# A two-layer decoder on eight cores: zero operands for the filler products on TensorE, and none in two of the pauses

## The diff under test

The fillers read a new tile of zeros, `NOUGHT`, as both operands; before, they read the selectors `SELQ`, which hold ones on a few diagonals and zeros elsewhere. Shape and type stay (128x128 stationary, 128x512 moving, bf16). The 20 fillers at the end of narrow full attention, in front of the first experts, go, with two of TensorE's waits between them; so do the 24 of the `finish` behind the first experts, in front of wide self-attention (`source` is "x" there). 91 fillers stay.

```diff
--- before.py
+++ after.py
@@ -93,6 +93,7 @@
         self.SELQ = self.sb("SELQ", [P, NPART, H, HROWS], BF16)
         self.SELK = self.sb("SELK", [P, NPART, H, HROWS], BF16)
         self.MAXCOL = self.sb("MAXCOL", [P, 1], F32)
+        self.NOUGHT = self.sb("NOUGHT", [P, S], BF16)
 
         self.ps_s = ctx.enter_context(nc.psum_tensor("ps_s", [P, 4, 512], F32))
         self.ps_t = ctx.enter_context(nc.psum_tensor("ps_t", [P, 2, 512], F32))
@@ -160,6 +161,7 @@
                 nc.gpsimd.memset(c.SELK[:, :, :, :], 0.0)
                 nc.gpsimd.memset(c.CTT[:, KC:], 0.0)
                 nc.gpsimd.memset(c.neghalf[:, :], -0.5)
+                nc.gpsimd.memset(c.NOUGHT[:, :], 0.0)
                 make_line(pool)
 
             @block.tensor
@@ -311,8 +313,7 @@
 
 
     for _ in range(n):
-        c.nc.tensor.matmul(bank, c.SELQ[:, 0, 0:2, :].rearrange("p h r -> p (h r)"),
-                           c.SELQ[:, 0, 0:8, :].rearrange("p h r -> p (h r)"), start=True, stop=True)
+        c.nc.tensor.matmul(bank, c.NOUGHT[:, 0:P], c.NOUGHT[:, :], start=True, stop=True)
 
 
 def head_rows(j):
@@ -1294,13 +1295,7 @@
                 keep_clock(c, c.ps_t[:, 1, :], 3)
                 turn_context()
                 output()
-                keep_clock(c, c.ps_s[:, 0, :], 7)
-                pe.wait_ge(s_stat, QT)
-                keep_clock(c, c.ps_s[:, 0, :], 4)
-                pe.wait_ge(s_stats, 1)
-                keep_clock(c, c.ps_s[:, 0, :], 5)
                 back()
-                keep_clock(c, c.ps_f[:, :], 4)
 
             @block.scalar
             def _(act):
@@ -1521,10 +1516,11 @@
                         pe.wait_ge(s_ct, i + 1)
                         nc.tensor.matmul(OUT_BANKS[i], CT[:, i, :], WO[:, :], start=True, stop=True).then_inc(s_o, 1)
                 if out is None:
-                    keep_clock(c, c.ps_s[:, 0, :], 6 if source == "ctx" else 4)
-                    pe.wait_ge(s_stats, 1)
-                    keep_clock(c, c.ps_s[:, 0, :], 4)
-                    if norms == 2:
+                    if source == "ctx":
+                        keep_clock(c, c.ps_s[:, 0, :], 6)
+                        pe.wait_ge(s_stats, 1)
+                        keep_clock(c, c.ps_s[:, 0, :], 4)
+                    if source == "ctx" and norms == 2:
                         pe.wait_ge(s_rstd, 1)
                         keep_clock(c, c.ps_s[:, 0, :], 4)
                         pe.wait_ge(s_rstd, 2)
@@ -1534,7 +1530,8 @@
                     for i in range(QT):
                         pe.wait_ge(s_n, i + 1)
                         nc.tensor.transpose(CT_BANKS[i], (X if WB is None else R2)[:, i, :], c.ident[:, :]).then_inc(s_t2, 1)
-                    keep_clock(c, c.ps_f[:, :], 4)
+                    if source == "ctx":
+                        keep_clock(c, c.ps_f[:, :], 4)
 
             @block.scalar
             def _(act):
```

## The computation

```python
x = _layernorm(x + _L0_attn_ref(x, ...))              # 16 heads of 8, causal
x = _layernorm(x + _L0_xattn_ref(x, ctx_1024, ...))   # 16 heads of 8, one key and value head
x = _layernorm(x + _L0_ffn_ref(x, ...))               # h = x + attention(ln1(x)); h + experts(ln2(h)), 8 experts, 512 wide
x = _layernorm(x + _L1_attn_ref(x, ...))              # 16 heads of 64, over layer_norm(x)
x = _layernorm(x + _L1_xattn_ref(x, ctx_1024, ...))   # 16 heads of 64
x = _layernorm(x + _L1_ffn_ref(x, ...))               # 8 experts and a shared one, 256 wide
```

## Where the time went without the edit

| | |
|---|---|
| time, median of 3 runs | 459.5 us (458.97 to 463.14) |
| profiled execution: its time, the slowest core's span | 459.2 us, 457.4 us |
| spans of the eight cores | 453.9 to 457.4 us |
| mean granted TensorE clock | 0.915 to 0.923 |
| TensorE matmuls busy | 410.0 us, 90% of the span |
| VectorE, ScalarE, GpSimd busy | 256.6, 225.9, 71.0 us |
| filler products (L314), all stages | 135 |

### Profiler output for the unedited kernel

The page is one execution under the profiler, slowest core; times in us unless marked ns, Lnnn a source line. Parts: engine busy times, 40 slices in busy tenths (PEclk is TensorE's granted clock), DMA queues, the critical chain, the costliest instruction groups (busy, mean ns, idle before and its releaser), DMA issues. The chain is left out here.

```text
span 457.4 us, 6789 instructions; the slowest of 8 cores (453.9 to 457.4 us)
## 1 busy us (share of the span) xinstructions
PE 410.0 (90%) x2374; PEld 231.9 (51%) x2374; DVE 256.6 (56%) x780; ACT 225.9 (49%) x472; POOL 71.0 (16%) x84
## 2 busy tenths in 40 slices
PE   5899998799798988887999999969999999887995
PEld 3455554335443721121347767734555656636694
DVE  4876774457657688870361321353856656146554
ACT  3487896278534547678363242203755565014521
POOL 6000000430160000000179800032000000014100
PEclk9999999999999989999998888868888888899999
DMA  3520000089200000000050000004600000000000
GB/s 63 93 16 0 1 2 1 0 213 258 85 2 0 2 1 3 0 4 1 1 181 4 0 0 2 0 1 131 179 1 1 0 1 1 0 1 1 1 1 11
DMA packets 26267, 14.48 MB, mean 32 GB/s; under 512 B 10925, under 2 KB 24314, under 8 KB 26234
## 3 DMA queue, kind: packets, MB, share of 16 engines
q1 hardware_dynamic: 25802, 13.86, 12.2%
q10 hardware_dynamic: 432, 0.20, 0.2%
HBM read 13.79 MB, written 0.13 MB: 30 GB/s over the span
## 5 line engine op out<-in xcount | busy, mean ns | idle before, releaser
L1379 DVE TENSOR_REDUCE c_NM<-ps_s 128x1 f32<-128x512 f32 x64 | 40.9, 685 | 9.3 <-PE ps_s L1190 9.1
L2286 PEld LDWEIGHTS ps_t<-expert_weights,f_HT 128*128 128x128 f32 x256 | 35.4, 223 | 4.2 <-issue 4.2
L2286 PE MATMUL ps_t<-expert_weights,f_HT 128*128 128x128 f32 x256 | 35.3, 307 | 0.0
L617 DVE CUSTOM_DVE_ANT_0 a_PR<-ps_s,a_TAB 128x128 f32<-128x128 f32 (+1 forms) x64 | 28.8, 488 | 11.6 <-PE ps_s L475 11.1
L2345 DVE SCALAR_TENSOR_TENSOR X<-ps_t,GATE,X 128x128 f32<-128x128 f32 x32 | 9.0, 345 | 44.2 <-PE ps_t L2286 44.2
L554 ACT ACTIVATE a_PR<-a_PR,a_NM 128x128 f32<-128x128 f32 (+1 forms) x64 | 31.4, 553 | 2.1 <-DVE a_NM L623 2.1
L2321 ACT ACTIVATE f_HT<-ps_s,small_L_ffn_b 128x512 f32<-128x512 f32 x26 | 17.5, 687 | 29.2 <-PE ps_s L2260 29.2
L1842 ACT ACTIVATE d_PT<-ps_t 128x512 f32<-128x512 f32 x32 | 18.8, 591 | 21.7 <-PE ps_t L1742 21.1
L2398 POOL TENSOR_SCALAR BH<-DIST 128x640 f32<-128x640 f32 x16 | 29.1, 1826 | 0.7
L2260 PE MATMUL ps_s<-XT,expert_weights 128*128 128x512 f32 x52 | 28.5, 684 | 0.0
L1317 ACT ACTIVATE c_PT<-ps_t 128x512 f32<-128x512 f32 x42 | 23.8, 600 | 8.4 <-PE ps_t L1208 7.1
(11 more groups left out here) (423 smaller groups left out, 786.5 us busy)
## 6 DMA issues: line engine op xcount, KB each, us to landing
expert_weights<-in_L_ffn_w SPq DMA_DIRECT2D x16, 256.0 KB, 5.9
expert_weights<-in_L_ffn_w SPq DMA_DIRECT2D x24, 128.0 KB, 3.2
small_L_ffn_b<-in_L_ffn_b SPq DMA_DIRECT2D x1, 512.0 KB, 7.8
e_Wk<-in_L_xattn_Wk SPq DMA_DIRECT2D x1, 512.0 KB, 4.8
e_Wv<-in_L_xattn_Wv SPq DMA_DIRECT2D x1, 512.0 KB, 6.4
e_Wq<-in_L_xattn_Wq SPq DMA_DIRECT2D x1, 512.0 KB, 7.4
e_Wo<-in_L_xattn_Wo SPq DMA_DIRECT2D x1, 512.0 KB, 8.7
d_Wq<-in_L_attn_Wq SPq DMA_DIRECT2D x1, 512.0 KB, 5.3
```

The source lines that it names most:

```text
L617: rel.inc(nc.vector.tensor_tensor_reduce(out=PR[:, n % (LEAD + 1), qt, 0:k], in0=c.ps_s[:, qt, 0:k], in1=TAB[:, QT * P - k:], scale=1.0, s ...
L1379: nc.vector.tensor_reduce(NM[:, u % 2, j, qt:qt + 1], MBANKS[m % 3], AX.X, ALU.max, negate=True).then_inc(s_max, 1)
L2286: mm = nc.tensor.matmul(c.ps_t[:, e % 2, q * P:(q + 1) * P], HT[:, e % 2, ch, q * P:(q + 1) * P], w.W2[:, e, ch, :], start=(ch == 0), stop ...
```

## Timing with the edit

The kernel now needs 4.1% less time.

The change makes the kernel 4.1% faster: 442.89 us (median of 4 executions, 441.72 to 473.95) against 459.32 us (458.97 to 463.14), a ratio of 0.9592 with a 95% interval of 0.9485 to 0.9699. A later comparison gave 441.62 against 459.06 us, 0.9625 (0.9548 to 0.9702).

The account below looks back on a forecast made before the run. The prediction took the kernel as bound by TensorE in its dense stages, at the clock granted there. First pause +1.5 us net, second pause 0 and zeros 0 summed to +1.5 us: 461.0 us, range 452.0 to 465.5.

Parts of the forecast that it names:

- Cost of the cold start: After the quiet pauses: about 4 us of experts at half speed, +2.0 us; some 5 us of wide self-attention, about 1.9 us.
- Time regained in the second pause: Before wide self-attention: without fillers ahead of the transposes and stage's end, the stage starts 1.5 to 2 us sooner.
- Zeros for selectors: In the remaining fillers: products of the same shape and count hold the clock as before, 0 us.
- The step that failed: In the first experts: the clock's drop from 1.00 to 0.81 may come some us later, returning about 0.5 us.
- The way to faster: In wide self-attention: quiet pauses or zeros lift the 0.81 limit, 14 us over 76 us, giving 446 us; chance 0.20.

## Looking back

### Why the prediction was wrong: the limit on the clock was taken as given

The main cause of the outcome is that TensorE's granted clock no longer falls to 0.81 in the first experts and in wide self-attention, and it is the 20 fillers taken out in front of the experts that bring this. The clock falls or not for two neighbouring cores at a time; a pair is counted as fallen where its cores took 450 us or more instead of 429 to 444 (467 and more in the kernel with added quiet). Over all executions of the later comparisons, kernels whose fillers run right up to the experts fell to 0.81 in 68 of 100 pairs of cores (before 36 of 60, with zeros in all fillers 18 of 24, with only the fillers in front of the experts put back 14 of 16). Kernels in which TensorE is quiet right before the experts did in 13 of 88; with the four executions of the changed kernel in the first comparison it is 15 of 104. A chip has four pairs and the slowest sets the time: in the later comparisons the kernel before had a fallen pair in all 15 executions, the changed kernel in one of its 8 in all (the one of 473.95 us).

The counts say when a limit came only together with a trace. A pair of 473 us whose trace was kept had it already 105 us ahead of the experts. Eight of the 68 and five of the 15 lie as high (469 us or more, 486 with added quiet); without them it is 60 of 92 against 10 of 99, and the contrast stays.

- **Cost of the cold start.** Forecast: about 4 us of the experts at half speed, +2 us against a full clock, and in wide self-attention 5 us at half speed, 1.9 us against 0.81. The mechanism was right, the first term somewhat small. The experts of the changed kernel ran at half speed for 5.5 us on core 0 and for 7.4 us on core 3. Where no limit was on, the experts took 57.2 us behind a filled pause and 59.6 to 60.9 us behind a quiet one; wide self-attention 75.8 and 77.4 to 78.6 us: 2.4 to 3.7 and 1.6 to 2.8 us. Cores of the kernel before that met no limit had a median span of 433.1 us, those of the changed kernel 437.8 us. Among undisturbed cores the change is thus a loss of some 4.7 us; the forecast had +1.5 us in sum, for cores at 0.81 before and after.
- **Time regained in the second pause.** Forecast: the stage behind it starts 1.5 to 2 us sooner, since the fillers stood in front of the transposes. On core 3 the pause went from 13.2 to 11.4 us. That this and the cold start cancel was right too, for cores that stay at 0.81: with only the fillers in front of the experts put back, such cores took 100.8 to 101.4 us for the pause and wide self-attention together, those of the kernel before 101.0 to 101.9 us.
- **Zeros for selectors.** Forecast: no effect. With zeros in all fillers and none removed the kernel took 463.36 us beside 462.7 us, and its unlimited cores had a median span of 433.6 us against 433.1 us: zeros hold the clock as selectors do. With the selectors back and the removal kept it took 442.39 us beside 462.7 us, the whole gain.
- **The step that failed.** "The drop from 1.00 to 0.81 may come some us later, which returns about 0.5 us." This term of the sum took the limit as given, in the experts and in wide self-attention, and let it come later at most. On all eight cores of the profiled execution it did not come at all. What it is worth shows between cores of one execution: on one that keeps 1.00 the experts take 57.2 us instead of 67.7 and wide self-attention 75.8 instead of 88.2, 22.9 us in sum where the forecast had 0.5. The two stages are a third of the kernel, 156.5 of 457.4 us. On core 3 the two stages gave 7.1 and 11.2 us, cold starts included. The way to faster was named (14 us, for wide self-attention alone) and given a chance of 0.2; it left out the experts, and its 446 us stood outside the range of 452.0 to 465.5 us.
- **What the trace of before did hold.** In it all eight cores fell to 0.81 between 236 and 238 us, 5 to 8 us into the experts, which had begun at full clock behind a filled pause. That does not show that another start keeps the clock, which took the experiments, but it gave no better ground for a later drop than for none. That the 0.81 is no fixed price for dense products was visible too: the second experts, the same kind of products and behind fillers as well, ran at 1.00 from 427 to 451 us on core 3.

Is it the fillers or the start? With all fillers kept and some 9 us of quiet put behind each of the two pauses the kernel took 461.33 us, no longer than before in spite of 18 us of added idle time, and in five of seven executions no pair fell to 0.81 in the two stages. So the load of the fillers is not the cause. Where the experts kept their clock behind a quiet pause, two things came together, the quiet of TensorE and a start at half speed; which of the two protects is not told apart. Nor is a start at full clock enough to bring the limit: 32 of the 100 pairs with fillers right before the experts kept 1.00, and with the fillers in front of wide self-attention put back all eight cores of a profiled execution entered that stage at full clock and kept it (439.25 us). What was measured is how often pairs fall, not a rule that settles each case; why one falls and its neighbour does not is open.

The Trainium skill's page "TensorE: Matmul & The Clock Gate", section "Seeing it yourself", tells of a peak-current limit that takes the whole die to 13/16 of the clock once a third core on it has started dense matmuls, and holds it while the load lasts. The traces agree in the level (0.81), in its coming a few microseconds into the experts, and in its holding while these last. They differ in three things, and there the measurement decides: with zeros in all fillers cores 4 and 5 fell to 0.81 while 6 and 7 of the same die stayed at 1.00, so it acted on pairs; with only the fillers in front of the experts put back it outlived a pause of 11.5 us, in which TensorE did nothing for 8.6 us; and all eight cores ran dense products on real data at 1.00 for 48 us at a time after the change (244 to 292 us on core 3). By the page's rule alone the change would have brought nothing but its cold starts.

### What to carry to other kernels

Filling a pause keeps TensorE warm, worth 1.6 to 3.7 us of the stage behind it here. But it also keeps TensorE busy up to that stage and lets it begin at full clock, and in front of the first experts, long and dense on all cores, this made a pair of cores far likelier to fall to 0.81, at a price of 23 us. Look at the granted clock in the middle of long dense stages, not only at their start: where it stands at 0.81, try a quiet pause in front of the stage where the 0.81 begins. The other pauses may well stay filled; of these runs only the one in front of wide self-attention was tried alone, and its best execution was the shortest of all, its median not. Take many executions, since the limit comes by chance, and compare the cores within one execution: a core that kept its clock tells what the stage takes without the limit.

### What the runs showed of the hardware that was not expected

- The 0.81 comes or not by pairs of neighbouring cores: with zeros in all fillers one execution had 432 to 437 us for six cores and 457 us for the other two, at mean clocks of 0.97 to 0.99 and 0.91 to 0.92.
- Once on, it survived an unfilled pause of 11.5 us: the clock went from 0.81 to 0.50 and back to 0.81; it ended at the end of wide self-attention, at 399 to 401 us on all eight cores of the kernel before.
- It does not need a dense stage to begin: with only the fillers in front of the experts put back, one pair of cores fell to 0.81 at 138 us, in narrow full attention, where TensorE was busy for 1.03 us of the two from 138 to 140 us. It went through half speed several times, held until 408 us, and the pair took 473 us.
- It is a matter of chance by execution: the kernel before, on one chip, had one, two or three of its four pairs held back from execution to execution, and its time, set by the slowest, still lay between 458.8 and 462.9 us in 13 of 15.
- Products of zeros keep the clock at full speed and bring it back there: with zero operands the fillers took 379 ns each, as before, and the clock of core 3 stood at 1.00 from 90 to 160 us, the filled pauses between the narrow attentions among it. With the zero fillers in front of wide self-attention put back, core 0 did nothing else from 296 to 300 us, and its clock went from 0.50 (296 to 298 us) to 1.00 (300 to 302 us).
